# Experts of three batches on slots sorted by expert, unrolled turns and eight-step square roots in a two-layer attention kernel

**Profiler page.** One profiled execution on the slowest core, in us unless ns is written; L12 is line 12 of the kernel. 1 busy time (PEld: TensorE's weight loads), 2 busy tenths in 40 slices (PEclk: granted clock), 3 DMA queues, 4 the chain that ended last, 5 costly groups with the idle time before them and its releaser, 6 DMA issues.

```text
span 589.0 us, 9351 instructions
## 1 busy us (share of the span) xinstructions
PE 500.4 (85%) x3329; PEld 288.1 (49%) x3329; DVE 373.5 (63%) x1222; ACT 288.7 (49%) x453; POOL 44.3 (8%) x54
## 2 busy tenths in 40 slices
PE   1687465778999999888999998799999999779897
PEld 1222132135427485445427585364446776167686
DVE  8796566666876566468757558568767567167312
ACT  1355131535573554755673544754755544725342
POOL 3300004000200004002000004003000000000000
PEclk9799595596999999999999999999999999899999
DMA  6630100000001000000001000000000000000000
GB/s 173 211 108 3 49 1 0 1 0 1 2 1 52 2 2 1 0 2 19 0 1 51 0 1 0 0 1 19 1 2 0 1 2 1 0 2 18 2 0 19
DMA packets 14655, 10.99 MB, mean 19 GB/s; under 512 B 4488, under 2 KB 11928, under 8 KB 14616
## 3 DMA queue, kind: packets, MB, share of 16 engines
q1 hardware_dynamic: 13752, 10.04, 5.9%
q10 hardware_dynamic: 864, 0.47, 0.3%
HBM read 9.45 MB, written 1.05 MB: 18 GB/s over the span
## 4 chain that ended last, share of the span: by engine, by line
PE 69%; DVE 16%; ACT 10%; issue 4%; DMA 0%; DVEq 0%; ACTq 0%
PE ps L1211 17%; PE ps L1291 9%; PE ps L1199 6%; PE ps L1201 4%; PE ps L1200 4%; DVE q_feat L984 4%; PE ps L1407 4%; ACT probs L582 4%; PE ps L1325 3%; PE ps L1332 3%; PE ps L1372 3%; PE ps L1276 2%; ACT hidden L502 2%; PE ps L1411 2%; PE ps L1273 2%
## 5 line engine op out<-in xcount | busy, mean ns | idle before, releaser
L502 ACT ACTIVATE hidden<-ps,eb 128x512 f32<-128x512 f32 x128 | 87.9, 687 | 128.1 <-PE ps L1201 127.9
L1211 PEld LDWEIGHTS ps<-ew,hidden 128*128 128x128 f32 x1024 | 128.2, 192 | 17.3 <-ACT hidden L502 3.0
L1211 PE MATMUL ps<-ew,hidden 128*128 128x128 f32 x1024 | 133.2, 277 | 3.0 <-ACT hidden L502 1.6
L984 DVE TENSOR_REDUCE q_feat<-ps 128x6 f16<-128x924 f32 (+1 forms) x96 | 94.6, 1017 | 19.8 <-PE ps L1332 10.1
L582 ACT ACTIVATE probs<-ps 128x1024 f32<-128x1024 f32 x80 | 78.0, 1026 | 31.1 <-PE ps L1276 16.5
L914 DVE SCALAR_TENSOR_TENSOR y_sum<-ps,comb,y_sum 128x128 f32<-128x128 f32 x128 | 35.6, 343 | 38.4 <-PE ps L1211 34.8
L990 DVE COPY o_t<-ps 128x512 f32<-128x512 f32 x32 | 21.8, 690 | 54.5 <-PE ps L1291 54.2
L1199 PE MATMUL ps<-x_hi,ew_hi 128*128 128x512 f16 x128 | 49.5, 387 | 4.8 <-ACT hidden L502 3.0
L1200 PE MATMUL ps<-x_lo,ew_hi 128*128 128x512 f16 x128 | 48.8, 381 | 0.0
L1201 PE MATMUL ps<-x_hi,ew_lo 128*128 128x512 f16 x128 | 48.6, 379 | 0.0
L1325 PE MATMUL ps<-k_blocks,q_hi_t 64*128 64x462 f16 (+1 forms) x192 | 35.4, 372 | 13.3 <-DVE q_feat L984 6.7
(11 more groups left out here) (239 smaller groups left out, 661.2 us busy)
## 6 DMA issues: line engine op xcount, KB each, us to landing
hidden<-moe_w_dram SPq DMA_DIRECT2D x1, 2048.0 KB, 8.3
x_in<-x_dram SPq DMA_DIRECT2D x4, 256.0 KB, 2.8
out_dram<-y_sum SPq DMA_DIRECT2D x4, 256.0 KB, 2.3
ctx_t<-ctxt_dram SPq DMA_DIRECT2D x4, 141.0 KB, 2.6
ctx_k<-ctx_km_dram SPq DMA_DIRECT2D x4, 128.0 KB, 3.2
m_key<-mask_t_dram SPq DMA_DIRECT2D x4, 128.0 KB, 2.9
m_tok<-mask_tm_dram SPq DMA_DIRECT2D x4, 77.0 KB, 2.8
kv_bias<-kv_bias_in_dram ACTq DMA_DIRECT2D x1, 256.0 KB, 5.7
```

Of the source, the lines that this page charges most:

```text
L502: nc.scalar.activation(hidden[:, e % 2, c], hidden_bank(m, n), ACT.Gelu, bias=eb1[:, n:n + 1], scale=1.0 / W1_SCALE).then_inc(gelu.sem, 1)
L984: nc.vector.tensor_reduce(shift[:, :, h0:h0 + n], scores.rearrange("p s (h k) -> p s h k", k=KEYS), AX_X, ALU.max, negate=True).then_inc(m ...
L1211: mm = nc.tensor.matmul(bank(6 + e % 2)[:, t * D:(t + 1) * D], hidden[:, e % 2, c, t * P:(t + 1) * P], ew2[:, e, c], start=(c == 0), stop= ...
```

**Timings so far.**

| | us |
|---|---|
| median of 3 runs (lowest, highest) | 591.99 (589.79, 595.88) |
| the profiled execution's own time | 590.83 |
| its span | 589.0 |
| first scores of turn 0 to first scores of turn 1 (chain of waits) | 24.88 to 145.97 |
| turns 1 and 2 | 129.6 each |
| turn 3 | 129.4 |
| tail | 55.4 |
| busy in the span: TensorE, VectorE, ScalarE, GpSimd | 500.4, 373.5, 288.7, 44.3 |
| granted TensorE clock, 15 to 145 us; each later turn | 0.77; 0.99 to 1.00 |
| one dependent VectorE step of 128x4: busy; start to next start | 0.16; 0.20 |

**Task.**

```python
# x: (4, 512, 128) after the second attention, normalised; E = 8 experts, hidden size 512, TOP_K = 2
x_hyper = _project_to_ball(x @ Wp + bp)
...
dist = jnp.arccosh(arg)
routing_logits = -dist / math.sqrt(CURVATURE)
top_v, top_i = jax.lax.top_k(routing_logits, TOP_K)
top_w = jax.nn.softmax(top_v, axis=-1)
comb = jnp.sum(jax.nn.one_hot(top_i, E, dtype=x.dtype) * top_w[..., None], axis=2)
h = jax.nn.gelu(jnp.einsum('bnd,edf->bnef', x, W1) + b1, approximate=False)
y = jnp.einsum('bnef,efd->bned', h, W2) + b2
out = jnp.einsum('bne,bned->bnd', comb, y)
```

**Change tried.** For batches 0 to 2 the 1,024 (token, choice) pairs are sorted by expert into 15 tiles of 128 slots, each tile of one expert. TensorE ranks the choices with a triangular matrix, VectorE makes slot numbers and an expert number per tile in 16 steps, GpSimd scatters token rows (float16 high and low halves) to DRAM with eight indirect transfers, they are loaded back by slot, transposed, multiplied with the weights of the tile's expert (addressed by a register), and the outputs are stored, gathered by eight indirect transfers and added with the two weights of each token. The slot work of a batch starts later in the turn (from the point `hq_1`) and its last six pieces come in the next turn, before the BitNet part. Batch 3 stays dense in the tail. All turns are written out instead of looped. The inverse square roots, used by every layer norm and by the routing, take 8 steps instead of 11. The first weights' bias enters by a fourth matmul instead of the GELU's bias.

```diff
-NEWTON = 3
-LN_STEPS = 3 + 3 * NEWTON
-CENTROID_STEPS = 7 + 3 * NEWTON
-
-DISTANCE_STEPS = 18 + 2 + 3 * NEWTON
-RANK_STEPS = DISTANCE_STEPS + 2 + 3 * NEWTON + 2 + 2 * TILES
-ROUTE_STEPS = RANK_STEPS + 10
+ROOT_STEPS = 8
+LN_STEPS = 1 + ROOT_STEPS
+CENTROID_STEPS = 5 + ROOT_STEPS
+DISTANCE_STEPS = 18 + ROOT_STEPS
+RANK_STEPS = DISTANCE_STEPS + ROOT_STEPS + 2 + 2 * TILES
+CHOICE_STEPS = RANK_STEPS + 3
+ROUTE_STEPS = CHOICE_STEPS + 6
...
+CHOICES = 2
+SLOT_TILES = (CHOICES * SEQ - EXPERTS) // P + EXPERTS
+SLOTS = SLOT_TILES * P
+PACKED = 8
+ROUND_128 = 128.0 * ROUND
+LOAD_TILES = 4
+LOADS = -(-SLOT_TILES // LOAD_TILES)
+COUNTS = TILES * EXPERTS
+SORT_STEPS = 16
+BASE_STEP, PLACES_STEP = 6, 9
+SORT_CONSTANTS = 7 + PACKED + 3
+SLOT_WORK = [("in", 0)]
+for _k in range(SLOT_TILES):
+    SLOT_WORK.append(("up", _k))
+    if _k + 1 < SLOT_TILES:
+        SLOT_WORK.append(("in", _k + 1))
+    if _k:
+        SLOT_WORK.append(("down", _k - 1))
+SLOT_WORK.append(("down", SLOT_TILES - 1))
+SLOT_POINTS = {"hq_1": 1, "hq_3": 2, "norm2": 9, "copied_norm2": 2, "query1": 1, "max1_0": 2, "max1_1": 1, "max1_3": 2,
+               "max1_4": 1, "max1_6": 2, "max1_7": 1, "max1_9": 2, "max1_10": 1, "shift1": 2, "ready1": 1, "out1": 3,
+               "copied1": 2, "norm3": 4}
+SLOT_STEPS, _at = {}, 0
+for _name, _n in SLOT_POINTS.items():
+    SLOT_STEPS[_name] = SLOT_WORK[_at:_at + _n]
+    _at += _n
+LEFT_OVER = SLOT_WORK[_at:]
+UP_IN_TURN = sum(kind == "up" for kind, _ in SLOT_WORK[:_at])
...
+        def slot_bank(k):
+            return bank(5 if k % 2 else 7)
+        slots_in = [nc.dram_tensor(f"slots_in{i}", (SLOTS, 2 * D), F16, kind="Internal").ap() for i in range(2)]
+        slots_out = [nc.dram_tensor(f"slots_out{i}", (SLOTS, D), F32, kind="Internal").ap() for i in range(2)]
+        def load_part(n):
+            return slice(n * LOAD_TILES, min((n + 1) * LOAD_TILES, SLOT_TILES))
...
+            def load_slots(m):
+                wait(sp, scattered, m, 16 * TILES * CHOICES)
+                for n in range(LOADS):
+                    part = load_part(n)
+                    if m == 0:
+                        sp.wait_ge(s_zero, 32)
+                    else:
+                        wait(sp, slot_tr, m - 1, part.stop)
+                    sp.dma_start(slot_rows[:, part],
+                                 slots_in[m % 2].rearrange("(j p) d -> p j d", p=P)[:, part]).then_inc(rows_in[n].sem, 16)
+            def store_slots(m, n):
+                wait(sp, slot_out, m, n + 1)
+                part = load_part(n)
+                sp.dma_start(slots_out[m % 2].rearrange("(j p) d -> p j d", p=P)[:, part],
+                             y_rows[:, n % 2, 0:part.stop - part.start]).then_inc(slots_stored[n].sem, 16)
...
+            for b in range(1, BATCH):
+                if b + 1 < BATCH:
+                    load_next(b + 1)
+                if b >= 2:
+                    store_slots(b - 2, LOADS - 1)
+                load_slots(b - 1)
+                for n in range(2):
+                    store_slots(b - 1, n)
+                if b >= 2:
+                    store(b - 2)
+                store_slots(b - 1, 2)
+            store_slots(BATCH - 2, LOADS - 1)
...
+            def split_rows(m):
+                wait(pool, ln_out[3], m, TILES)
+                if m:
+                    wait(pool, scattered, m - 1, 16 * TILES * CHOICES)
+                nc.gpsimd.tensor_copy(rows[:, :, 0:D], xn[:]).then_inc(split.sem, 1)
+                wait(pool, split, m, 1)
+                nc.gpsimd.tensor_tensor(rows[:, :, D:2 * D], xn[:], rows[:, :, 0:D], ALU.subtract).then_inc(split.sem, 1)
+            def scatter(m):
+                wait(pool, sort, m, PLACES_STEP)
+                wait(pool, split, m, 2)
+                if m == 0:
+                    pool.wait_ge(s_zero, 32)
+                for t in range(TILES):
+                    for n in range(CHOICES):
+                        k = t * CHOICES + n
+                        nc.gpsimd.indirect_dma_start(
+                            slots_in[m % 2], bass.IndirectOffsetOnAxis(ap=places[m % 2][:, k:k + 1], axis=0),
+                            rows[:, t], None, bounds_check=SLOTS - 1).then_inc(scattered.sem, 16)
+            def gather(m):
+                for n in range(LOADS):
+                    wait(pool, slots_stored[n], m, 16)
+                if m:
+                    wait(pool, sparse_used, m - 1, TILES * CHOICES)
+                for k in range(TILES * CHOICES):
+                    nc.gpsimd.indirect_dma_start(
+                        y_back[:, k], None, slots_out[m % 2],
+                        bass.IndirectOffsetOnAxis(ap=places[m % 2][:, k:k + 1], axis=0),
+                        bounds_check=SLOTS - 1).then_inc(gathered.sem, 16)
...
-            with pool.Fori(1, BATCH) as b:
+            for b in range(1, BATCH):
                 turn(b, True)
             square(BATCH - 1)
+            gather(BATCH - 2)
...
+            def slot_work(m, work):
+                for kind, k in copies_first(work):
+                    if kind == "in":
+                        wait(act, slot_tr, m, k + 1)
+                        if k >= 2:
+                            wait(act, slot_h, m, k - 1)
+                        nc.scalar.activation(slot_t[:, k % 2].rearrange("p h k -> p (h k)"),
+                                             slot_bank(k).bitcast(F16)[:, 0:2 * P], ACT.Copy).then_inc(slot_in.sem, 1)
+                    elif kind == "up":
+                        wait(act, slot_h, m, k + 1)
+                        if k >= 2:
+                            wait(act, slot_y, m, k - 1)
+                        elif m:
+                            wait(act, slot_y, m - 1, SLOT_TILES)
+                        nc.scalar.activation(slot_hidden[:, k % 2], slot_bank(k).rearrange("p (c k) -> p c k", c=CH),
+                                             ACT.Gelu, scale=1.0 / W1_SCALE).then_inc(slot_g.sem, 1)
+                    elif k % LOAD_TILES == LOAD_TILES - 1 or k == SLOT_TILES - 1:
+                        n = k // LOAD_TILES
+                        wait(act, slot_y, m, k + 1)
+                        if n >= 2:
+                            wait(act, slots_stored[n - 2], m, 16)
+                        elif m:
+                            wait(act, slots_stored[n + 2], m - 1, 16)
+                        used = k % LOAD_TILES + 1
+                        nc.scalar.activation(y_rows[:, n % 2, 0:used],
+                                             bank(6)[:, 0:used * D].rearrange("p (j d) -> p j d", d=D),
+                                             ACT.Copy).then_inc(slot_out.sem, 1)
...
-                then(nc.vector.tensor_scalar(root.bitcast(I32), a.bitcast(I32), 1, None, ALU.logical_shift_right))
-                then(nc.vector.tensor_scalar(root.bitcast(I32), root.bitcast(I32), -1, RSQRT_GUESS, ALU.mult, ALU.add))
-                for _ in range(NEWTON):
-                    then(nc.vector.tensor_tensor(t, root, root, ALU.mult))
-                    then(nc.vector.scalar_tensor_tensor(out=t, in0=t, scalar=-0.5, in1=a, op0=ALU.mult, op1=ALU.mult))
-                    then(nc.vector.scalar_tensor_tensor(out=root, in0=t, scalar=1.5, in1=root, op0=ALU.add,
-                                                        op1=ALU.mult))
+                then(nc.vector.tensor_scalar(root.bitcast(I32), a.bitcast(I32), -0.5, RSQRT_GUESS, ALU.mult, ALU.add))
+                then(nc.vector.tensor_tensor(t, root, root, ALU.mult))
+                then(nc.vector.tensor_tensor(t, t, a, ALU.mult))
+                then(nc.vector.scalar_tensor_tensor(out=t, in0=t, scalar=-10.0 / 3.0, in1=t, op0=ALU.add, op1=ALU.mult))
+                then(nc.vector.scalar_tensor_tensor(out=root, in0=t, scalar=5.0, in1=root, op0=ALU.add, op1=ALU.mult))
+                then(nc.vector.tensor_tensor(t, root, root, ALU.mult))
+                then(nc.vector.scalar_tensor_tensor(out=t, in0=t, scalar=-27.0 / 1024.0, in1=a, op0=ALU.mult,
+                                                    op1=ALU.mult))
+                then(nc.vector.scalar_tensor_tensor(out=root, in0=t, scalar=9.0 / 16.0, in1=root, op0=ALU.add,
+                                                    op1=ALU.mult))
...
+            def sort_choices(m):
+                step = [0]
+                def then(instruction):
+                    step[0] += 1
+                    instruction.then_inc(sort.sem, 1)
+                    wait(dve, sort, m, step[0])
+                eights = [P, EXPERTS, EXPERTS]
+                by_choice = [P, TILES, CHOICES, EXPERTS]
+                padded, end, start = (e8[:, i] for i in range(3))
+                ranks, base = bank(7)[:, 0:COUNTS], weighted[:, :, 0]
+                wait(dve, ranked, m, 1)
+                then(nc.vector.tensor_scalar(padded, bank(7)[:, COUNTS:COUNTS + EXPERTS], 63.5, ROUND_128, ALU.add,
+                                             ALU.add))
```

(181 more changed lines are left out.)

262 lines of the change are left out of this document (173 added, 89 removed), and 6 rows, old and new, of the table EXPERT_STEPS.

**Predicted.** TensorE is busy 120.7 of 129.6 us a turn, but VectorE or ScalarE often holds it, so only chain time counts. Net gain 9 to 13, say 11, a turn; three turns 33, first turn's roots 2: 592 - 35 = 557 us, range 535 to 584.

**Outcome.** The kernel now needs 0.66% more time.

The changed kernel takes 596.92 us (592.32 to 604.17, 42 runs) against 592.17 us before (588.39 to 598.78, 42 runs): a ratio of 1.0066 (95% interval 1.0044 to 1.0088). That is a loss of 0.7%, clear of the noise but under 2%, so by a margin of 2% the two times are the same. The ratio takes the fast runs alone and the medians take all, which is why 0.7% is 4 us and the medians lie 4.8 us apart. The forecast was 557 us.

The account below looks back on a forecast made before the run.

Parts of the forecast that it names:

- scatters and gathers: Between sort and first slot use the scatter has over 20 us, so it and the gathers were expected hidden.
- The clock: In turns with expert work, a TensorE that idles more may get a lower clock, a loss of 1 to 2 us.
- The maxima of the first attention without hidden products: First attention's maxima lose all hidden products of the experts: a gain of about 4.5 us a turn.
- Low half of x and adds behind the last norm: The low half of x and the expert adds before it go: a gain of 3 us a turn.
- The second attention's maxima: First scores to exponentials: 14.35 us without expert work, 17.45 with it; some slot work stays, gain 2 to 3.
- Shorter roots: Four norm roots a turn lose three steps of 0.20 us each: a gain of 2.4 us a turn.
- The sort: Sixteen sort steps before the last output copy, 2.4 us of them visible: a loss in each turn.
- The BitNet part: An add that held the BitNet residual goes, a gain of 1 us a turn; norm roots counted separately.
- The premise: In turns with expert work, removed matmul time is worth only what lies on the chain.
- half of 70 us of expert products: Per batch, outputs take 33.3 us and hidden products 36.7; about half goes, in three of four batches.
- The feared other side: TensorE's register addresses, sixteen matmuls per tile at 0.15 us, 36 us a batch; with late transfers 605 us; slower 0.07.
- The other half of that way: Late indirect transfers in front of the BitNet products add 5 us a turn; part of the 605 us case.

**Why the prediction was wrong.**

The forecast was 557 us (535 to 584) and the kernel takes 596.9, slower by 0.7% than before. Of the 40 us between them 15.6 went with the indirect transfers, which the forecast took as hidden, and 24.3 are a sum whose gains were sized too high.

**The main cause of the loss: indirect transfers of GpSimd hold back TensorE's announcements.** The forecast took scatters and gathers as hidden, because over 20 us lie between the sort and the first use of a slot. That is true of their data and beside the point. While GpSimd issued eight indirect transfers (about 1 us each, 0.30 between them), products that TensorE had finished were announced (by the semaphore on which the other engines wait) up to 5.85 us late. At 307.2 us TensorE transposed slot rows; ScalarE, which waited for nothing else, began to copy them at 313.28, 1.18 us after the last transfer ended. The chain of waits has this as 8.66 us in turn 2, 8.61 in turn 3 and 5.05 in the tail, under an unknown queue. With plain transfers of the same bytes in place of the indirect ones the kernel took 581.3 us issued by SyncE (0.9824 of before, 0.9766 to 0.9881) and 582.8 issued by GpSimd, no announcement came late by over 0.8 us, and with SyncE as issuer the stretch from the residual add to the quantised input fell from 13.7 and 14.2 us in turns 2 and 3 to 10.1 and 9.6, and the tail from 66.7 to 59.5. So the indirect transfers turned a gain of 1.8% into a loss of 0.7%. That TensorE's announcements are held under them was shown both ways, by taking them away (no late announcement) and by shifting them: with the sort, and so the scatters, 3 us later, two more links of the chain fell under them and the kernel took 607.7 us, 11 more, where the same move with plain transfers took 3.8 more (585.2 against 581.3, intervals overlapping). Not found is how the announcements are held, and whether it is the transfers' kind or only that eight of them keep GpSimd for 10.5 us and eight plain ones for 4.3; a late one 1.5 us behind the first, with the sort moved, speaks for the kind.

The Trainium skill, "SBUF — State Buffer", section "SBUF: two separate sides", says that among the engines' ports of SBUF only the pair shared by GpSimd and VectorE causes contention, and that TensorE never waits there. The trace agrees as far as issue goes: during the scatters TensorE's matmuls still started about 0.06 us apart. What was late was the announcement.

**The clock was low for longer than before, and at one place that cost 4 us.** The forecast took off 1 to 2 us a turn for it. In turn 2 TensorE stood idle from 308.4 to 313.7 us, behind the held announcements, and the clock is at its half from 311.1 to 317.9 us; the seven microseconds from 311 have a mean of 0.51.

```profile
300.00:311.00 11.00, 6.00 (x58) 4.93 (x54) 9.35 (x38) 0.59 (x1) 7.36 (x7) 1.00 0.34 104
311.00:318.00 7.00, 4.28 (x28) 4.17 (x29) 3.17 (x14) 1.47 (x3) 0.97 (x1) 0.51 0.06 20
```

In the clock's records of the profiled runs, low stretches make 131 us of the changed kernel, 110 us with plain transfers and 67 us of the kernel before; what they cost in all was not measured. The one of turn 2 is there with plain transfers too (from 314.1 us on, 6.8 us long); around the held stretch of turn 3 the low one is 13.7 us long against 6.8, in the tail 10.2 against 3.4. Another (410 to 420 us) fell on the first attention of turn 3 and made it 26.9 us in place of 22.7. It lies ahead of any indirect transfer of that turn. Such a stretch of 10.2 us also fell on a first attention with the sort moved (turn 3) and with constant addresses (turns 0 to 2); of the four kernels with plain transfers only one has it, in turn 0, ahead of all slot work. Whether the indirect transfers have a part in it stays open, and its 4 us are not laid to them here. The Trainium skill, "TensorE: Matmul & The Clock Gate", section "What's actually happening", gives 1.2 GHz to an idle array and 2.4 to a busy one; these two levels are what the records show.

**Without the indirect transfers 24 us of the forecast were still missing: each turn with expert work gained 2 us and not 11.** From before to plain transfers turn 1 went from 129.6 to 127.3 us, turn 2 from 128.3 to 126.2 and turn 3 from 128.2 to 125.9; the first turn ended 5.3 us earlier (2 forecast), though in other runs with the short roots it ended anywhere from 6.5 us earlier to 0.2 later, and the tail grew from 58.0 to 59.5 (nothing forecast). Part of that is a slip in adding up: the forecast's own terms give 8.5 to 10.5 us a turn and not 9 to 13, so about 561.5 us and not 557. The rest are its terms. By stages of turn 2 (before to plain transfers):

- The maxima of the first attention without hidden products: 4.5 us forecast, 17.7 to 15.1 measured, 2.6. VectorE's twelve reductions of about 1.0 us stand behind the products that went.
- Low half of x and adds behind the last norm: 3 forecast, 8.7 to 7.6 measured, 1.1.
- The second attention's maxima: 2 to 3 us of gain forecast, 20.0 to 20.6 measured, a loss. This was the wrong sign. Twelve pieces of slot work were placed in it, four tiles of about 2.1 us of TensorE each, 8.4 us, and the dense pieces there had cost as much: six hidden products of 0.65 us and five output products of 0.89. Register addresses are part of it: with constant ones this stage took 19.8 us.
- The second attention itself: no term forecast, 21.2 to 22.3 measured, a loss of 1.1.
- Shorter roots: 2.4 us a turn forecast. In the old kernel alone they moved the time by nothing clear (0.9971, 0.9911 to 1.0032): turn 0 ended 2.8 us earlier, and the later turns were no shorter. The forecast laid all four norms on the chain, but in turns full of expert products TensorE fills the time.
- The norm and the quantising behind the first attention: one of those roots, 0.6, forecast, 10.6 to 10.1 measured.
- The sort: 2.4 us of loss forecast, 20.3 to 22.7 measured. This term was right.
- The BitNet part: 1 us of gain and a root of 0.6 forecast, 29.9 to 27.8 measured; a little more than forecast.

The premise, that removed matmul time is worth only what lies on the chain, held; the prices were too high. The forecast also had half of 70 us of expert products gone from each turn. TensorE's busy time fell by only 12 to 17 us a turn with plain transfers (119.3 to 120.7 before, 102.3 to 107.8 after), at a clock of 0.91 to 0.95 in place of 0.99 to 1.00; where the clock was low, slot matmuls started 0.11 us apart and not 0.06. With three quarters of the slot products left out the turns were still 122.5 to 125.3 us long, at a clock of 0.83 to 0.86, so halving them did not reach 118.6, which 11 us off 129.6 would make.

**The feared other side did not come.** Sixteen register-addressed matmuls took 1.04 us, and 0.90 with constant addresses: 0.009 us each, not 0.15. The other half of that way, indirect transfers that cost 5 us a turn, came near in size (3.6 and 4.6 us between the residual add and the quantised input of turns 2 and 3) but by another mechanism: not the data were late, but TensorE's announcements.

**What to carry to other kernels.**

Put no short chain between TensorE and ScalarE or VectorE under a run of indirect transfers on GpSimd, even where their data are wanted much later: here such links were held for up to 6.4 us each. In a trace the sign is a wait on an unknown queue under or just behind those transfers (the three long ones of the changed kernel ended 1.1 to 1.3 us after the last of them), while the producer's instruction is long over. And before removed work is priced, take the same stage with that work thinned out (or a turn that lacks it) as the bound: here turns with a quarter of the products were only 0.6 to 4.2 us shorter.

**What the runs showed of the hardware that was not expected.**

An indirect transfer of 128 rows kept GpSimd 0.97 to 1.44 us, eight of them 10.5 us; eight plain ones of the same bytes 4.3 us. A finished matmul's semaphore update could come 0.8 to 6.4 us after it while such transfers were issued (all three profiled kernels with indirect transfers had it, and of the six without, the kernel before among them, none had one over 0.8 us). It did not begin with the first transfer: in the tail of the changed kernel the first late one is of a matmul some 6 us behind it, with the sort moved already 1.4 us behind it. In the same stretches VectorE's dependent steps went on at 0.20 us from one to the next.
